# An image and mixture-of-experts kernel: the tokens routed in two parts, with the last image pair finished inside the expert blocks, and extra TensorE products in places where TensorE waits

**Profile.** The page is one execution under the profiler, slowest core; times in us unless marked ns, Lnnn a source line. Parts: engine busy times, 40 slices in busy tenths (PEclk is TensorE's granted clock), DMA queues, the critical chain, the costliest instruction groups (busy, mean ns, idle before and its releaser), DMA issues.

```text
span 415.0 us, 7449 instructions
## 1 busy us (share of the span) xinstructions
PE 307.9 (74%) x1731; PEld 236.7 (57%) x1732; DVE 236.3 (57%) x1006; ACT 130.9 (32%) x443; POOL 165.0 (40%) x187
## 2 busy tenths in 40 slices
PE   1586989989888997888474605999988888899300
PEld 1264577868676877766352304776676667667200
DVE  1424565878878586777546332656555555455254
ACT  0213324151514051503020122545544545445100
POOL 2001020211554655556264570455455454555500
PEclk9958999999999899996966565999999999999855
DMA  7623140405120001010010132322222222221097
GB/s 232 210 68 97 43 142 19 123 10 188 70 91 28 28 20 35 20 35 33 20 34 27 46 99 52 79 68 74 79 66 76 65 77 66 68 67 46 15 323 277
DMA packets 29945, 33.37 MB, mean 80 GB/s; under 512 B 5096, under 2 KB 23740, under 8 KB 29658
## 3 DMA queue, kind: packets, MB, share of 16 engines
q1 hardware_dynamic: 23312, 22.00, 17.9%
q0 software_dynamic: 4384, 8.60, 6.3%
q10 hardware_dynamic: 2218, 2.42, 1.6%
HBM read 21.76 MB, written 11.75 MB: 81 GB/s over the span
## 4 chain that ended last, share of the span: by engine, by line
PE 44%; issue 23%; POOL 14%; DVE 6%; DMA 5%; SPq 2%; ACT 2%; another core or an unknown queue 1%; ACTq 1%; POOLq 0%; DVEq 0%
POOL rows_dram L410 9%; PE bank L1324 8%; PE bank L1312 6%; PE bank L1307 5%; PE bank L1308 4%; PE bank L1317 4%; PE bank L1302 3%; PE bank L833 3%; DMA w_high<-moe_dram 2%; PE bank L876 2%; POOL ln_rstd L437 2%; SPq L1160 2%; PE bank L978 2%; POOL ln_rstd L433 2%; DMA small<-in_small 2%
## 5 line engine op out<-in xcount | busy, mean ns | idle before, releaser
L1132 POOL DMA_INDIRECT moe_dram<-ys,xs x72 | 70.6, 981 | 72.4 <-DVE ys L1249 45.6
L410 POOL DMA_INDIRECT rows_dram<-row,slot x64 | 63.0, 985 | 20.7 <-issue 17.9
L1249 DVE SCALAR_TENSOR_TENSOR ys<-b_all,xs,bank 128x128 f32<-128x128 f32 x72 | 25.0, 348 | 45.6 <-PE bank L1324 22.0
L1324 PE MATMUL bank<-w_all,gatedt 128*128 x288 | 44.6, 277 | 2.5 <-issue 1.7
L1259 DVE SCALAR_TENSOR_TENSOR gated<-bank,xs,silu 128x256 f32<-128x256 f32 x72 | 34.8, 483 | 13.8 <-ACT silu L1183 9.7
L1307 PE MATMUL bank<-w_high,x_high 128*128 x72 | 35.8, 497 | 7.0 <-ACT x_high L1171 7.0
L1324 PEld LDWEIGHTS bank<-w_all,gatedt 128*128 128x128 f32 x288 | 37.7, 191 | 4.0 <-issue 4.0
L1183 ACT ACTIVATE silu<-bank 128x256 f32<-128x256 f32 x72 | 27.6, 383 | 34.0 <-PE bank L1312 22.9
L1312 PE MATMUL bank<-w_high,x_low 128*128 x72 | 31.6, 439 | 3.0 <-issue 2.6
L978 PE MATMUL bank<-zhat,const 121*128 121x256 f32 (+1 forms) x128 | 31.2, 399 | 0.0
L1175 ACT ACTIVATE gatedt<-bank 128x256 f32<-128x256 f32 x72 | 27.5, 382 | 10.4 <-PE bank L1317 8.6
(11 more groups left out here) (172 smaller groups left out, 597.5 us busy)
## 6 DMA issues: line engine op xcount, KB each, us to landing
xs<-rows_dram SPq DMA_DIRECT2D x72, 66.0 KB
xc<-in_x SPq DMA_DIRECT2D x8, 256.0 KB, 2.8
wgv<-in_wg SPq DMA_DIRECT2D x8, 256.0 KB, 3.1
wgv<-in_wv SPq DMA_DIRECT2D x8, 256.0 KB, 3.4
xt<-in_xt SPq DMA_DIRECT2D x4, 512.0 KB, 4.6
xt<-moe_dram SPq DMA_DIRECT2D x8, 256.0 KB, 5.9
w_high<-moe_dram SPq DMA_DIRECT2D x8, 256.0 KB, 6.6
out<-w_high ACTq DMA_DIRECT2D x8, 256.0 KB, 5.5
```

The source lines that it names most:

```text
L410: pool.indirect_dma_start(rows_dram, bass.IndirectOffsetOnAxis(ap=slot[:, f % 2, 2 * t + k:2 * t + k + 1], axis=0), row[:, f % 2, t, k, :] ...
L1132: pool.indirect_dma_start(moe_dram, bass.IndirectOffsetOnAxis(ap=xs[:, u, C + 1:C + 2].bitcast(U32), axis=0), ys[:, u, :], None, bounds_ch ...
L1324: last = pe.matmul(bank_y[v][:, 0:C], gatedt[:, v, h * P:(h + 1) * P], w2_all[:, bass.ds(e * (2 * C) + h * C, C)], start=(h == 0), stop=(h ...
```

**Timings so far.**

| | before |
|---|---|
| device time, median of 3 runs | 418.15 us |
| lowest and highest run | 415.37 and 425.0 us |
| device time of the profiled execution | 416.88 us |
| span of its trace | 415.0 us |
| mean granted TensorE clock | 0.889 of full speed |
| busy: TensorE, weight loads, VectorE, ScalarE, GpSimd | 307.9, 236.7, 236.3, 130.9, 165.0 us |
| the chain that ended last, by share | TensorE 44%, issue 23%, GpSimd 14%, VectorE 6%, DMA 5% |

**Task.**

```python
def _L0_conv_ref(x, K_w, K_b, conv0_w, conv0_b, ln_w, ln_b, conv1_w, conv1_b):
...
    B, C, H, W, K = (16, 128, 16, 16, 7)
    LN_EPS = 1e-05
    b, c, h, w = x.shape
    kk = K_w.shape[0]
    k = int(round(kk ** 0.5))
    hw = h * w
    query = x.reshape(b, c, hw)
    key = jnp.einsum('bchw,oc->bohw', x, K_w) + K_b[None, :, None, None]
    key = key.reshape(b, kk, hw).transpose(0, 2, 1)
    key = jax.nn.softmax(key, axis=1)
    filters = jnp.einsum('bcn,bnk->bck', query, key).reshape(b, c, k, k)
    filters = jnp.einsum('bcij,oc->boij', filters, conv0_w) + conv0_b[None, :, None, None]
    mean = jnp.mean(filters, axis=(1, 2, 3), keepdims=True)
    var = jnp.var(filters, axis=(1, 2, 3), keepdims=True)
    filters = (filters - mean) * jax.lax.rsqrt(var + LN_EPS)
    filters = filters * ln_w[None] + ln_b[None]
    filters = jax.nn.relu(filters)
    filters = jnp.einsum('bcij,oc->boij', filters, conv1_w) + conv1_b[None, :, None, None]
    wgt = filters.reshape(b * c, 1, k, k)
    x_r = x.reshape(1, b * c, h, w)
    pad = k // 2
    out = jax.lax.conv_general_dilated(x_r, wgt, window_strides=(1, 1), padding=[(pad, pad), (pad, pad)], feature_group_count=b * c, dimension_numbers=('NCHW', 'OIHW', 'NCHW'))
    return out.reshape(b, c, h, w)
def _L1_attn_ref(x):
    import jax, jax.numpy as jnp
    import numpy as np
    q = jnp.tanh(x)
    scale = 1.0 / jnp.sqrt(jnp.asarray(x.shape[-1], dtype=x.dtype))
    scores = jnp.einsum('bsd,btd->bst', q, q) * scale
    a = jax.nn.softmax(scores, axis=-1)
    return jnp.einsum('bst,btd->bsd', a, x)
...
def _L1_ffn_ref(x, router_w, router_b, w1, b1, wg, bg, wv, bv, w2, b2):
...
    import numpy as np
    B, S, D = (4, 512, 128)
    E, H, K = (8, 256, 2)
    def _moe_forward(x, router_w, router_b, w1, b1, wg, bg, wv, bv, w2, b2):
        b, s, d = x.shape
        xf = x.reshape(-1, d)
        T = xf.shape[0]
        scores = xf @ router_w + router_b
        probs = jax.nn.softmax(scores, axis=-1)
        topk_p, topk_i = jax.lax.top_k(probs, K)
        gates = jnp.zeros((T, E), xf.dtype).at[jnp.arange(T)[:, None], topk_i].set(topk_p)
        h = jnp.einsum('td,edh->teh', xf, w1) + b1[None]
        gated = jax.nn.silu(jnp.einsum('teh,ehf->tef', h, wg) + bg[None]) * (jnp.einsum('teh,ehf->tef', h, wv) + bv[None])
        y = jnp.einsum('tef,efd->ted', gated, w2) + b2[None]
        out = jnp.einsum('ted,te->td', y, gates)
        return out.reshape(b, s, d)
    return _moe_forward(x, router_w, router_b, w1, b1, wg, bg, wv, bv, w2, b2)
...
x = x + _L0_conv_ref(_gn(x), L0_conv_K_w, L0_conv_K_b, L0_conv_conv0_w, L0_conv_conv0_b, L0_conv_ln_w, L0_conv_ln_b, L0_conv_conv1_w, L0_conv_conv1_b)
t = _to_tokens(x)
t = t + _L1_attn_ref(_ln_t(t))
t = t + _L1_ffn_ref(_ln_t(t), L1_ffn_router_w, L1_ffn_router_b, L1_ffn_w1, L1_ffn_b1, L1_ffn_wg, L1_ffn_bg, L1_ffn_wv, L1_ffn_bv, L1_ffn_w2, L1_ffn_b2)
x = _from_tokens(t, x)
return x
```

**Patch.** The eight pairs are split in a first part of six and a second part of two. Each part has its own counts, its own table, its own `rows_dram` and its own `moe_dram`. The first part has 2 x 6 x 512 / 128 + 7 = 55 blocks and the second 2 x 2 x 512 / 128 + 7 = 23, so 78 blocks in all, written out without a loop, in a ring of 14 buffers. The rounds end two earlier (12 instead of 14): the stage E of the last pair is cut in pieces that stand between the blocks 2 to 30, the rest of the rows of pair six is scattered behind the last round, and those of the last pair between the blocks' own sends; one of a pair's four tiles is scattered in the round in which its places are known, and not in the next. The products of the experts' weights move to the rounds 1 to 8. The results of the first six pairs are loaded from block 68 on and added between the blocks 62 to 73 as VectorE counts them; those of the last two pairs come behind the last block, with the loads on two queues. All stores are on SyncE's queue, and the results lie in other buffers than before. The PSUM banks are shared out anew; the transposed hidden values have one bank instead of two. `keep_busy` adds products of the identity with 256 constant columns that nobody reads, ahead of waits of TensorE in the first four and the last two rounds, ten more ahead of block 0, and a few beside the router of the last pairs.

```diff
@@ -61,8 +61,11 @@
 REGION = TOKENS + P
 ROWS = EXPERTS * REGION + P
 ROW = C + 4
-UNROLL = 12
-BLOCKS = -(-(2 * TOKENS // P + EXPERTS - 1) // UNROLL) * UNROLL
+SPLIT = 6
+HALVES = ((0, SPLIT), (SPLIT, PAIRS))
+COUNTS = tuple(2 * (end - begin) * PAIR_TOKENS // P + EXPERTS - 1 for begin, end in HALVES)
+BLOCKS = sum(COUNTS)
+RING = 14
 SKIP = 1 << 20
...
         sent = [sem("sent0"), sem("sent1")]
         STAGES = 7
-        rounds = PAIRS + STAGES - 1
+        rounds = PAIRS + STAGES - 3
+        LAST = PAIRS - 1
+        def base_at(e):
...
         CC = 3
-        expert_rounds = [1, 2, 3, 4, 5, 6, PAIRS + 3, PAIRS + 4]
+        expert_rounds = list(range(1, EXPERTS + 1))
...
                 experts["constants"](pool)
                 def dispatch(f, tiles):
@@ -408,16 +419,14 @@
...
                     n, a, b, c, d, e, f = stages(i)
                     if f is not None:
-                        pool.wait_ge(row_done, f + 1)
-                        pool.wait_ge(row2_done, f + 1)
-                        dispatch(f, range(0, TILES // 2))
+                        dispatch(f, range(1, TILES // 2))
                     if b is not None:
                         pool.wait_ge(fvar_done, b + 1)
                         pool.tensor_tensor(frstd[:, :], fvar[:, :], minus_half[:, 0:2], ALU.pow).then_inc(frstd_done, 1)
@@ -431,11 +440,23 @@
                         pool.wait_ge(ln_var_done, c + 1)
                         after(pool, z_done, c)
                         pool.tensor_tensor(ln_rstd[:, :], ln_var[:, :], minus_half[:, :], ALU.pow).then_inc(ln_rstd_done, 1)
+                    if e is not None:
+                        pool.wait_ge(row_done, e + 1)
+                        pool.wait_ge(row2_done, e + 1)
+                        dispatch(e, range(0, 1))
                     if d is not None:
                         pool.wait_ge(ln2_var_done, d + 1)
                         after(pool, z2_done, d)
                         pool.tensor_tensor(ln2_rstd[:, :], ln2_var[:, :], minus_half[:, :], ALU.pow).then_inc(ln2_rstd_done, 1)
-                experts["gpsimd"](pool)
+                dispatch(LAST - 1, range(1, TILES))
+                def last_dispatch(t):
+                    pool.wait_ge(row_done, PAIRS)
+                    pool.wait_ge(row2_done, PAIRS)
+                    dispatch(LAST, range(t, t + 1))
+                experts["gpsimd"](pool, last_dispatch)
             @block.scalar
...
+                    dve.tensor_copy(slot[:, e % 2, :], slotf[:, :]).then_inc(row_done, 1)
+                def last_pair(j):
+                    if j == 2:
+                        rows_of(LAST)
+                    if j == 10:
+                        logits_of(LAST)
+                    if j == 11:
+                        best_of(LAST)
+                    if j == 12:
+                        best_index_of(LAST)
+                    if j == 13:
+                        chosen_of(LAST)
...
+                        exp_reciprocal_of(LAST)
+                    if j == 18:
+                        weights_of(LAST)
+                    if j == 19:
+                        positions_of(LAST)
+                    if j == 20:
+                        chosen_positions_of(LAST)
+                    if j == 21:
+                        slots_of(LAST)
+                    if j == 22:
+                        slot_indices_of(LAST)
+                    if j == 24:
+                        experts["tables"](dve, 1, 0)
+                    if j == 25:
+                        experts["tables"](dve, 1, 1)
+                    if j == 26:
+                        experts["tables"](dve, 1, 2)
+                    if j == 30:
+                        experts["table"](dve, 1)
...
+                        exp_sum_of(e)
+                        if e == LAST - 1:
+                            experts["table"](dve, 0)
...
-                    if e == PAIRS - 1:
-                        experts["tables"](dve)
+                    if e == SPLIT - 1:
+                        experts["tables"](dve, 0)
...
                 pe.wait_ge(ld_c1, 32)
+                def keep_busy(bank, count):
+                    for _ in range(count):
+                        pe.matmul(bank, ident, const[:, 0:2 * P], start=True, stop=True)
...
-                    pe.wait_ge(z2_done, e + 1)
                     after(pe, gt_done, through(i, A))
                     after(pe, qt_done, through(i, D))
+                    if e >= PAIRS - 3 and e < LAST:
+                        keep_busy(bank_t[:, 0:2 * P], 3)
+                    pe.wait_ge(z2_done, e + 1)
                     for t in range(TILES):
                         last = pe.transpose(bank_t[:, t * P:(t + 1) * P], row[:, e % 2, t, 0, 0:C], ident)
                     last.then_inc(z2t_psum, 1)
...
                         pe.wait_ge(router_done, 1)
-                    pe.wait_ge(z2t_done, e + 1)
                     after(pe, fcen_done, through(i, B))
                     after(pe, filt_done, through(i - 1, B))
                     after(pe, pos_done, e)
+                    if e >= PAIRS - 3 and e < LAST:
+                        keep_busy(bank[:, 2 * P:4 * P], 2)
+                    pe.wait_ge(z2t_done, e + 1)
                     for t in range(TILES):
-                        last = pe.matmul(bank_b[:, t * EXPERTS:(t + 1) * EXPERTS], z2t[:, t * P:(t + 1) * P], router_d[:, :], start=True, stop=True)
+                        last = pe.matmul(bank[:, t * EXPERTS:(t + 1) * EXPERTS], z2t[:, t * P:(t + 1) * P], router_d[:, :], start=True, stop=True)
                     last.then_inc(logit_psum, 1)
...
+                    last.then_inc(rank_psum, 1)
+                def attention(i, d):
+                    pe.wait_ge(e_done, 4 * (d + 1))
+                    after(pe, t1_done, through(i, CC))
+                    after(pe, t2_done, d)
+                    for h in range(CHUNKS):
+                        for s in range(2):
+                            for k in range(CHUNKS):
+                                last = pe.matmul(bank_o[:, (h * 2 + s) * C:(h * 2 + s + 1) * C], e_attn[:, s, k, h * P:(h + 1) * P],
+                                                 z[:, d % 2, k * 2 + s, :], start=(k == 0), stop=(k == CHUNKS - 1))
+                    last.then_inc(attn_psum, 1)
                 def features_of_z(i, d):
-                    pe.wait_ge(z_done, d + 1)
                     after(pe, gt_done, through(i, A))
                     after(pe, z2t_done, through(i - 1, E))
                     after(pe, qt_done, d)
+                    if d == LAST:
+                        keep_busy(bank_t[:, 0:2 * P], 8)
+                    pe.wait_ge(z_done, d + 1)
...
                         after(pe, gt_done, a)
                         after(pe, qt_done, through(i - 1, D))
                         after(pe, z2t_done, through(i - 1, E))
+                        if a < 4:
+                            keep_busy(bank_t[:, 0:2 * P], (6, 0, 0, 4)[a])
+                        pe.wait_ge(g_done, a + 1)
...
                     if b is not None:
+                        if b < 2:
+                            keep_busy(bank_o[:, 0:2 * P], 3)
                         pe.wait_ge(fsqs_done, b + 1)
...
+                        if a == 0:
+                            keep_busy(bank_o[:, 0:2 * P], 9)
                         pe.wait_ge(kprob_done, a + 1)
...
+                    if d is not None and c is None:
+                        attention(i, d)
+                    if i == rounds - 1:
+                        experts["table_columns"](pe, 0)
                     if e is not None:
-                        if e == 0:
-                            pe.wait_ge(const_ready, 1)
-                        pe.wait_ge(either_done, e + 1)
-                        after(pe, fvar_done, through(i, B))
-                        for t in range(TILES):
...
-                        last.then_inc(rank_psum, 1)
+                        ranks(i, e)
                     if n is not None:
+                        if c is None:
+                            keep_busy(bank_o[:, 0:2 * P], (2, 2, 8)[i])
...
                         pe.wait_ge(bgt_done, 1)
-                experts["tensor"](pe)
+                def last_pair(j):
+                    if j == 5:
+                        router_input(rounds, LAST)
+                    if j == 8:
+                        router(rounds, LAST)
+                    if j == 17:
+                        ranks(rounds, LAST)
+                    if j == 28:
+                        experts["table_columns"](pe, 1)
+                experts["tensor"](pe, last_pair)
...
-    y_second = w_high.bitcast(F32)[:, :].rearrange("p (b t c) -> p b t c", b=PAIRS, t=TILES)
-    bank_k = banks[0]
-    bank_x, bank_h, bank_g, bank_y = banks[0:2], banks[2:4], banks[4:6], banks[6:8]
+    in_wgv = g["wgv"].rearrange("p a b f -> p (a b f)").rearrange("p (b t c) -> p b t c", t=TILES, c=C)
```

(217 more changed lines are left out.)

361 lines of the change are left out of this document (165 added, 196 removed).

**Forecast.** Three stretches in a row bound it: routing until block 0, 72 blocks at 1.83 us, result tail. Terms -30 + 2 - 6 + 11 + 5 + 2 - 11 = -27 us from 416.9 give about 390, written-out blocks perhaps 3 less: 387, 8 in 10 between 374 and 401.

**Outcome.** New time over old: 0.9592, so faster.

| | before | after |
|---|---|---|
| device time, median of 10 runs | 418.72 us | 399.9 us |
| lowest and highest run | 413.3 and 427.16 us | 395.54 and 401.92 us |
| ratio after to before | | 0.9592, 95% interval 0.9542 to 0.9643 |
| span of the trace | 415.0 us | 398.7 us |
| mean granted TensorE clock | 0.889 | 0.953 |

The change makes the kernel 4.1% faster, some 17 to 19 us, where about 31 us (418 to 387) were forecast. Some executions of one kernel are longer at a lower granted clock, and those more than 1.5% above its fastest are left out of the ratio here, so that it is not the ratio of the two medians (0.955). A table of the three stretches shows where the forecast and the traces part. Block 0 means its transpose, the first instruction of a block on TensorE.

The account below looks back on a forecast made before the run.

Parts of the forecast that it names:

- Step 1: Between the last attention and block 0: the first part's table needs six pairs, routed two rounds earlier, so 30 us go.
- the moved weight work: In the rounds: two weight products moved into full rounds give back about 2 us.
- block 0 can follow the last attention: End of the rounds: with the first part routed earlier, block 0 comes at about 223 us.
- Step 2: Early rounds and block 0, where the granted clock is low: unread products win some 3 us at each, 6 us go.
- Step 3: In the blocks: six more blocks at 1.83 us each cost 11 us.
- Step 4: Between blocks: last pair's router, ranks and table cost TensorE about 5 us; VectorE takes its share mostly for free.
- Step 5: In the blocks: written-out blocks lose some waits at loop turns, perhaps 3 us.
- Step 6: Behind the last block: the tail shrinks to two pairs, about half of its 22 us, so 11 us go.
- the sums between the blocks: Near block 70: the sums bring VectorE close to full and cost 2 us.
- The rival of the forecast: In the blocks: inserted pieces and single bank make engines wait in order; spacing 1.83 to 2.35 us, about 421 us; no separate chance.

**Why the prediction missed: the stalls behind the scatters between the blocks were not in the sum.**

The kernel became 4.1% faster (418.72 to 399.9 us, ratio 0.9592) where a fall to 387 us was forecast, likely between 374 and 401. The direction was right. The spans of the two traces differ by 16.3 us where 30 were forecast. The start of the kernel gave 4.5 us less than forecast and the end 1.9 more. The main cause of the gap is in the blocks, the products of the experts on 128 rows each, behind the rounds: their steps went from 1.83 to 2.03 us, 156.0 us in all, 11 us more than forecast, because GpSimd's scatters of the last pair's rows between the blocks bring steps of 4 to 5 us and, behind them, half the clock.

**What made the kernel faster.** Two parts of the change carry the gain. Loading and adding the results of six pairs during the blocks: with that alone put back behind the last block the kernel took 413.39 us (ratio 0.9882), 12 us more. And the unread products: without any the kernel took 410.79 us (ratio 0.9853), with 6 to 11 us as their worth (5.6 in the trace, about 7 by the two shorter executions, 11 by all four). Putting the last pair's routing between the blocks, so that they can start early, nets almost nothing: with that routing ahead of block 0 (its transpose is the first instruction of the blocks) the kernel took 401.95 us (ratio 0.9633, intervals overlap). Block 0 then came 18.3 us later, at 241.4 in place of 223.1 us, and the blocks took 16.0 us less.

**Step 1, the early start: -30, and with the products and the moved weight work -34; measured -29.5.** The last attention sum moved from 221.8 to 216.1 us, 5.7 us, more than the terms ahead of it had given (+2 for the moved weight products, -3 for the unread products in the early rounds); without any unread products it was at 221.0 us, so they gave 4.9 of it. What failed was "block 0 can follow the last attention", about 1 us behind it: it follows 7 us later. About 3 us of that are the padding rows of the first part, eight transfers of 66 KB issued one after the other on SyncE's queue, and the load of the first rows; with the ten unread products ahead of block 0 taken out, that chain ends last, and block 0 comes 3.0 us behind the last attention sum. The other 4 us are the ten products themselves. The forecast looked at TensorE and VectorE, and left out SyncE's queue and the length of the ten. That block 0 comes at 223.1 us, where the forecast had it at about 223 ahead of its other terms, is luck: an earlier attention and a longer way behind it cancel.

**Step 2, the unread products (products of the identity with constants, in places where TensorE waits): -6; measured -6 to -11.** The mechanism was right; the size fits at the low end and may be somewhat too small. The granted clock from 12 to 36 us rose from 0.72 to 1.00, and fell back to 0.72 with the products taken out. The Trainium skill, TensorE: Matmul & The Clock Gate, part 1, says of the clock that "the default state is throttled, and activity releases the throttle"; the trace agrees, by 0.72 without and 1.00 with the products. The chain of waits lays 7.40 us on the ten products ahead of block 0, and still the kernel without them was not faster, 403.26 us (ratio 0.9678, intervals just overlap).

**Step 3, six more blocks: +11; nothing speaks against it.** With 72 blocks in place of 78 the blocks took 5.6 us less and the time fell by 4.2 us only; a wait of VectorE for results that were not there yet (5.2 us) took back half of the 11, which no run shows whole.

**Step 4, the last pair's router, ranks and table between the blocks: +5, on TensorE; measured +16.** This is the failed step. Up to block 31, where nearly all of these pieces stand, the blocks took 5.9 us more than without them. In size that is what was priced, but about 2 us of it are not TensorE's work: ScalarE's exponential among the blocks' Silu makes it load its function table twice, 1.28 us each at 252.01 and 253.72 us, and the step there takes 3.4 us in place of 1.5. From block 31 to 43 they took 11.9 us more, and that term was missing. There GpSimd scatters the last pair's rows, four times two indirect DMAs (L421) between its sends of the blocks' results (L1270). In the timeline of the kernel after (start us, us, engine and line, in brackets the idle time ahead of it and what ended it):

```profile
279.61 0.96 POOL L421 DMA_INDIRECT rows_dram<-row,slot  x1 [0.30 <-issue]
280.03 0.64 PE L1516 MATMUL bank<-w_all,gatedt 128*128 x4
280.72 0.27 PE L1486 MATMUL bank<-const,xs 128*128 128x128 f32 x1
282.24 0.27 PE L1486 MATMUL bank<-const,xs 128*128 128x128 f32 x1
284.33 0.28 ACT L1337 ACTIVATE x_high<-bank 128x128 fp32r<-128x128 f32 x1 [3.33 <-remote]
284.36 0.35 DVE L1435 SCALAR_TENSOR_TENSOR ys<-b_all,xs,bank 128x128 f32<-128x128 f32 x1 [3.57 <-remote]
284.75 0.49 PE L1491 MATMUL bank<-w_high,x_high 128*128 x1 [2.24 <-ACT x_high L1337]
286.60 0.78 PE L1491 MATMUL bank<-w_high,x_high 128*128 x1
```

ScalarE (x_high, from L1486) and VectorE (ys, from L1516) both wait for products that TensorE by its records had finished 3.3 and 3.7 us earlier, and both go on at the same moment; "remote" says that the profile finds no releaser. TensorE runs dry for 2.24 us. Then it runs at half clock: the same product (L1491) takes 0.78 us in place of 0.48. A stall like this comes behind each of the four pairs of scatters, three of these groups have half the clock behind them, and over the 35 us from 282 to 317 the granted clock is 0.80 of full speed. With the four pairs of scatters ten blocks later and nothing else moved, the long steps moved too, from the blocks 32 to 40 to the blocks 40 to 51, and the clock was 1.00 where they had been and 0.82 where they went; the time stayed the same (399.35 us). With the scatters and the rest of the last pair's routing ahead of block 0 there was no step over 4 us and the clock was 1.00 in all blocks. That the scatters between the sends bring the long steps is shown by these two runs. A third fits: with the ten unread products taken out, six scatters of the pair before the last run on beside the blocks 1 to 5, and the step to block 6 became 5.5 us in place of 2.5, with both engines idle for 3.2 and 3.1 us. Why TensorE's signals then arrive late is not settled: no run here took the sends away or put the scatters on another queue.

**Step 5, written-out blocks in place of a loop: -3; measured nothing.** With the last pair's work ahead of them, the 78 written-out blocks took 1.82 us each, where the looped ones of before took 1.83.

**Step 6, the tail: -11; measured -12.9.** The stretch behind the last transpose fell from 32.5 to 19.6 us. With the results loaded behind the last block again it took 30.8 us, and the stretch in which VectorE's sums had stood, from block 62 to 77, took 26.9 us in place of 27.5: the sums between the blocks, priced at 2 us, cost 0.6. The chain at the end starts with the last send, whose landing takes 2.12 us. In the Trainium skill, Perfetto Trace Analysis, section on the DMA instruction of the SWDGE (GPSIMD), the end of such an instruction in the profile is the end of making its descriptors, not of the transfer; the trace agrees, since GpSimd's line of a send is 0.98 us long and the chain shows the 2.12 us of DMA behind it.

**The rival of the forecast** (spacing up to 2.35 us, time 421 us) named the right place and too large a size: the spacing became 2.03 us. It blamed the inserted pieces, by which engines wait for each other in order, and the single bank. The bank did not do it, as the kernel with the last pair ahead of block 0 kept it and had 1.82 us. The pieces did in part, the two table loads for one; the steps over 4 us went with the scatters. How much of the 5.9 us up to block 31 is waiting in order no run separates.

**What to carry to other kernels.**

Work that is moved out of a wait and into a full pipeline has to be priced there, and not by its busy time alone: eight indirect DMAs with 8 us of GpSimd's time, off the critical path, cost 12 us of longer steps, two thirds of the 18 us by which the blocks could start earlier. The transfers that an early start needs (padding rows, first load) belong in the sum as much as the arithmetic. Before a function goes between blocks that use another, look for table loads that it brings. And a part of the chain that is only there to keep the clock up cannot be valued by its length in the chain: take it out and time the kernel.

**What the runs showed of the hardware that was not expected.**

TensorE's signals can reach other engines several microseconds after the end of its records. In the kernel after both waiting engines idled 3.3 and 3.6 us and went on within 0.03 us of each other (284.33 and 284.36 us), 4 to 5 us behind two indirect DMAs of GpSimd that stood between its sends. Milder, the blocks without any interleaved work have what looks like the same habit: with the last pair ahead of block 0 most steps take 1.5 us and about every third takes 2.5 to 2.7, which makes the mean of 1.82 us, and at 295.0 us of that trace ScalarE and VectorE again go on together after 1.7 and 1.6 us of idle time. The clock adds to the cost: behind three groups of scatters of the kernel after it was at half speed for 3.4, 6.8 and 3.4 us, 13.6 us in all, in which TensorE can lose at most half, 6.8 us (an estimate, from the length of the stretches alone).

ScalarE loads its function table at the first block, now that nothing loads it ahead of time: 1.28 us at 223.92 us. It costs next to nothing there, because the first Silu, at 225.29 us, follows TensorE's last product for the block's hidden values (L1496), which ends at 225.25. The two loads at the exponential, 28 us later, stand in the way: VectorE waits 1.41 us for the Silu behind them, and TensorE 0.86 us for VectorE.

```profile
223.92 1.28 ACT L1348 ACT_TABLE_LOAD   x1
224.76 0.49 PE L1496 MATMUL bank<-w_high,x_low 128*128 x1 [0.16 <-issue]
225.29 0.38 ACT L1348 ACTIVATE silu<-bank 128x256 f32<-128x256 f32 x1
```
